# Order of TensorE's work in each slot of a fused attention and ternary feed-forward layer on one core

## The diff under test

TensorE issues in each slot the maximum pair, the score pair, both up fills where they are due, the sums, and then the small products. The first of the two halves of the sums that open a group of heads is done one slot later, together with the second. The small products and the engines' parts that feed or read them stand at other slots. Of the four squares of the feed-forward layer GpSimd does two, and ScalarE runs a Gelu of one column ahead of its wait for the up fills. The high part of q and k is copied from the FP32 values in SBUF instead of from PSUM. Two VectorE instructions take other forms. Left out of the diff below are the declarations and one moved statistics step.

```diff
@@ -38,7 +38,7 @@
 
 FIRST, LAST = -104, UNITS * (B - 1) + 98
 SETUP = -56
-U0, U1 = 71, 72
+U0 = 72
 
 
 def due(n, offset):
@@ -68,12 +68,12 @@
     for n in range(FIRST, LAST):
         if max_at(n):
             order.append(("max",) + max_at(n))
-        if due(n, U1) is not None:
-            order.append(("up", due(n, U1), 1))
         if score_at(n):
             order.append(("score",) + score_at(n))
         if due(n, U0) is not None:
             order.append(("up", due(n, U0), 0))
+        if due(n, U0) is not None:
+            order.append(("up", due(n, U0), 1))
     return order
 
 
...
@@ -276,10 +277,10 @@
                         rest_of_setup()
                 if due(n, -74) is not None:
                     xn_store(due(n, -74))
-                if due(n, -60) is not None:
-                    parts_out(due(n, -60), 0, Q_PART)
-                if due(n, -56) is not None:
-                    parts_out(due(n, -56), 1, K_PART)
+                if due(n, -61) is not None:
+                    parts_out(due(n, -61), 0, Q_PART)
+                if due(n, -58) is not None:
+                    parts_out(due(n, -58), 1, K_PART)
                 if due(n, -32) is not None:
                     rows_in(due(n, -32))
                 if due(n, -6) is not None:
@@ -445,7 +446,8 @@
 
             def square_sums(b):
                 take_misc(sm["ssq_copied"], b + 1)
-                wait(pe, sm["h2_done"], FT * (b + 1))
+                wait(pe, sm["h2_done"], 2 * (b + 1))
+                wait(pe, sm["h2p_done"], 2 * (b + 1))
                 blocks = h2[:, :, :].rearrange("p f (t g r) -> p f g t r", t=T, g=4)
                 for f in range(FT):
                     for g in range(4):
@@ -456,36 +458,38 @@
             def slot(n):
                 if max_at(n):
                     max_unit(*max_at(n))
-                if due(n, U1) is not None:
-                    up_fill(due(n, U1), 1)
-                late = step_at(n) and step_at(n)[1] % (STEPS // 2) == 0 and step_at(n)[2] == 0
-                if step_at(n) and not late:
-                    sum_step(*step_at(n))
-                if due(n, -74) is not None:
-                    xn_transpose(due(n, -74))
-                if due(n, -70) is not None:
-                    q_project(due(n, -70))
-                if due(n, -68) is not None:
-                    k_project(due(n, -68))
-                if due(n, -66) is not None:
-                    v_project(due(n, -66))
+                if score_at(n):
+                    score_unit(*score_at(n))
+                if due(n, U0) is not None:
+                    up_fill(due(n, U0), 0)
+                if due(n, U0) is not None:
+                    up_fill(due(n, U0), 1)
+                if step_at(n):
+                    b, w, half = step_at(n)
+                    if w % (STEPS // 2):
+                        sum_step(b, w, half)
+                    elif half == 1:
+                        sum_step(b, w, 0)
+                        sum_step(b, w, 1)
+                if due(n, -73) is not None:
+                    xn_transpose(due(n, -73))
+                if due(n, -69) is not None:
+                    q_project(due(n, -69))
+                if due(n, -67) is not None:
+                    k_project(due(n, -67))
+                if due(n, -65) is not None:
+                    v_project(due(n, -65))
                 if due(n, -7) is not None:
                     shift_transpose(due(n, -7), 0)
                 if due(n, 9) is not None:
                     shift_transpose(due(n, 9), 1)
-                if due(n, 69) is not None:
-                    xr_transpose(due(n, 69))
-                for t, at in enumerate((75, 76, 78, 79)):
+                if due(n, 70) is not None:
+                    xr_transpose(due(n, 70))
+                for t, at in enumerate((75, 77, 78, 80)):
                     if due(n, at) is not None:
                         down(due(n, at), t)
-                if due(n, 80) is not None:
-                    square_sums(due(n, 80))
-                if score_at(n):
-                    score_unit(*score_at(n))
-                if late:
-                    sum_step(*step_at(n))
-                if due(n, U0) is not None:
-                    up_fill(due(n, U0), 0)
+                if due(n, 82) is not None:
+                    square_sums(due(n, 82))
                 if n == SETUP:
                     setup_ff()
 
@@ -542,25 +546,16 @@
                     wait(act, sm["xrT_ready"], b)
                 normalise(xr, y[b % 2], rs["c"], half, "xr_done")
 
-            def q_high(b):
-                wait(act, sm["q_ready"], b + 1)
+            def whole(b, n):
+                wait(act, sm[("q_ready", "k_ready")[n]], b + 1)
+                wait(act, sm["low_done"], 2 * b - 1 + n)
+                nc.scalar.activation(qk[:, n, :], misc[:, :], ACT.Identity, bias=bias[:, n:n + 1], scale=1.0
+                                     ).then_inc(sm[("q_copied", "k_copied")[n]], 1)
+
+            def high(b, n):
+                wait(act, sm[("q_copied", "k_copied")[n]], b + 1)
                 wait(act, sm["parts_stored"], 12 * DMA * b)
-                nc.scalar.activation(parts[:, 0, 0, :], misc[:, :], ACT.Identity, bias=bias[:, 0:1], scale=1.0)
-
-            def q_whole(b):
-                wait(act, sm["low_done"], 2 * b - 1)
-                nc.scalar.activation(qk[:, 0, :], misc[:, :], ACT.Identity, bias=bias[:, 0:1], scale=1.0
-                                     ).then_inc(sm["q_copied"], 1)
-
-            def k_high(b):
-                wait(act, sm["k_ready"], b + 1)
-                wait(act, sm["parts_stored"], 12 * DMA * b)
-                nc.scalar.activation(parts[:, 0, 1, :], misc[:, :], ACT.Identity, bias=bias[:, 1:2], scale=1.0)
-
-            def k_whole(b):
-                wait(act, sm["low_done"], 2 * b)
-                nc.scalar.activation(qk[:, 1, :], misc[:, :], ACT.Identity, bias=bias[:, 1:2], scale=1.0
-                                     ).then_inc(sm["k_copied"], 1)
+                nc.scalar.copy(parts[:, 0, n, :], qk[:, n, :]).then_inc(sm["high_done"], 1)
 
             def copy_values(b):
                 wait(act, sm["v_placed"], b + 1)
@@ -581,7 +576,8 @@
 
             def gelu(b):
                 wait(act, sm["t_ready"], b)
-                wait(act, sm["h2_done"], FT * b)
+                wait(act, sm["h2p_done"], 2 * b)
+                nc.scalar.activation(warm[:, :], ones[:, 0:1], ACT.Gelu)
                 for n in range(2):
                     wait(act, sm["up_ready"], 2 * b + n + 1)
                     nc.scalar.activation(hT[:, 2 * n:2 * n + 2, :], ring_of("up", b, n)[:, :, :], ACT.Gelu
@@ -611,14 +607,12 @@
                 for half, at in enumerate((-76, -75)):
                     if due(n, at) is not None:
                         norm_x(due(n, at), half)
-                if due(n, -70) is not None:
-                    q_high(due(n, -70))
-                if due(n, -69) is not None:
-                    q_whole(due(n, -69))
-                if due(n, -68) is not None:
-                    k_high(due(n, -68))
-                if due(n, -67) is not None:
-                    k_whole(due(n, -67))
+                for which, at in enumerate((-69, -67)):
+                    if due(n, at) is not None:
+                        whole(due(n, at), which)
+                for which, at in enumerate((-68, -66)):
+                    if due(n, at) is not None:
+                        high(due(n, at), which)
                 if due(n, -67) == 0:
                     setup_bv()
                 if due(n, -14) is not None:
@@ -638,11 +632,11 @@
                         norm_c(due(n, at), half)
                 if due(n, 70) is not None:
                     xr_copy(due(n, 70))
-                for f, at in enumerate((73, 74, 75, 78)):
+                for f, at in ((0, 74), (2, 75)):
                     if due(n, at) is not None:
                         square(due(n, at), f)
-                if due(n, 79) is not None:
-                    t_copy(due(n, 79))
+                if due(n, 80) is not None:
+                    t_copy(due(n, 80))
                 if n == SETUP:
                     setup_ff()
 
@@ -736,7 +730,8 @@
             def split_shift(b, g):
                 wait(dve, sm["max_done"], UNITS * b + UNITS // 2 * (g + 1))
                 wait(dve, sm["shift_ready"], 2 * b + g - 1)
-                nc.vector.tensor_copy(shift[g][:, 0], neg_max[:, 8 * g:8 * g + 8, :]).then_inc(sm["shift_hi"], 1)
+                nc.vector.tensor_tensor(shift[g][:, 0], neg_max[:, 8 * g:8 * g + 8, :], neg_max[:, 8 * g:8 * g + 8, :],
+                                        ALU.max).then_inc(sm["shift_hi"], 1)
                 wait(dve, sm["shift_hi"], 2 * b + g + 1)
                 nc.vector.tensor_tensor(shift[g][:, 1], neg_max[:, 8 * g:8 * g + 8, :], shift[g][:, 0],
                                         ALU.subtract).then_inc(sm["shift_lo"], 1)
```

(51 more changed lines are left out.)

## The program it belongs to

```python
def _L0_attn_ref(embedded, Wq, bq, Wk, bk, Wv, bv, gamma, beta):
    ...
    q = embedded @ Wq.T + bq
    k = embedded @ Wk.T + bk
    v = embedded @ Wv.T + bv
    ...
    qk = jnp.einsum('bhqd,bhkd->bhqk', q, k)
    qk = jnp.where(jnp.isnan(qk), -jnp.inf, qk)
    qk = qk / jnp.float32(np.sqrt(s))
    p = jax.nn.softmax(qk, axis=-1)
    p = jnp.where(jnp.isnan(p), 0.0, p)
    v = jnp.where(jnp.isnan(v), 0.0, v)
    mask = jnp.triu(jnp.ones((s, s), dtype=p.dtype), k=0)
    p = p * mask
    z = jnp.einsum('bhqk,bhkd->bhqd', p, v)
    ...
    x = embedded + z
    ...
    out = (x - mu) * jax.lax.rsqrt(var + LN_EPS) * gamma + beta
    return out

def _ternary_linear(x, w):
    alpha = jnp.mean(jnp.abs(w))
    w_t = jnp.sign(w) * (jnp.abs(w) > 0.5 * alpha).astype(w.dtype)
    w_q = w + jax.lax.stop_gradient(w_t - w)
    d = x.shape[-1]
    rms = jnp.sqrt(jnp.sum(x * x, axis=-1, keepdims=True)) / jnp.sqrt(jnp.asarray(d, x.dtype))
    x_norm = x / (rms + EPS)
    return jnp.einsum('bsd,fd->bsf', x_norm, w_q)

# the feed-forward layer
h = jax.nn.gelu(_ternary_linear(x, w_up), approximate=False)
return _ternary_linear(h, w_down)

# the layer
x = x + _layernorm(_L0_attn_ref(_layernorm(x, axis=-1), ...), axis=-1)
x = x + _layernorm(_L0_ffn_ref(_layernorm(x, axis=-1), L0_ffn_w_up, L0_ffn_w_down), axis=-1)
return x
```

## Where the time went without the edit

| | before |
|---|---|
| time, median of 3 runs | 1129.62 us (1124.18 to 1134.43) |
| time of the profiled execution | 1124.26 us |
| span of the profiled execution | 1122.5 us |
| TensorE matmul, busy | 905.8 us, 81% |
| VectorE, busy | 826.7 us, 74% |
| ScalarE, busy | 776.5 us, 69% |
| GpSimd, busy | 616.5 us, 55% |
| row maximum (L696), x512 | 614.7 us, mean 1215 ns |
| exponential (L603), x512 | 519.2 us, mean 1023 ns |

### Its profile

How to read it: one execution, slowest core, us unless ns; L and a number is a source line. 1 busy time by engine, 2 the same in 40 slices (tenths; PEclk the granted TensorE clock), 3 DMA queues, 4 the chain that set the end, 5 groups by cost and what they waited for, 6 DMA issues and landing times.

```text
span 1122.5 us, 24412 instructions
## 1 busy us (share of the span) xinstructions
PE 905.8 (81%) x9197; PEld 349.0 (31%) x9197; DVE 826.7 (74%) x1489; ACT 776.5 (69%) x1059; POOL 616.5 (55%) x1185
## 2 busy tenths in 40 slices
PE   3357888888989888888889888888988888898844
PEld 1112222332323232332324233332323233333322
DVE  2498897787786878788786878878787878786221
ACT  2115767877777777777777777776877777777842
POOL 6414364665665555656564555656565565454642
PEclk9998999999999999999999999999999999999976
DMA  3525151506142241605142151605134060401000
GB/s 109 84 77 123 31 124 31 124 22 134 29 78 68 59 105 30 133 22 111 37 87 75 44 120 31 133 21 100 45 73 92 21 134 12 78 3 30 21 1 19
DMA packets 100645, 74.91 MB, mean 67 GB/s; under 512 B 8488, under 2 KB 100392, under 8 KB 100520
## 3 DMA queue, kind: packets, MB, share of 16 engines
q1 hardware_dynamic: 100528, 73.36, 30.2%
HBM read 39.19 MB, written 34.08 MB: 65 GB/s over the span
## 4 chain that ended last, share of the span: by engine, by line
PE 43%; ACT 19%; DVE 17%; issue 14%; DMA 3%; POOL 3%; SPq 1%; ACTq 0%; POOLq 0%; DVEq 0%
DVE neg_max L696 11%; ACT probs L603 8%; PE ring L340 8%; PE sums L380 6%; PE misc L441 6%; PE ring L364 6%; PE ring L354 4%; PE sums L391 3%; PE sums L385 2%; DMA k_rows<-part_dram 2%; ACT xr L517 2%; PE misc L397 2%; ACT a_out L517 2%; PE misc L414 2%; PE misc L425 2%
## 5 line engine op out<-in xcount | busy, mean ns | idle before, releaser
L696 DVE TENSOR_REDUCE neg_max<-ring 128x2 f32<-128x1024 f32 x512 | 614.7, 1215 | 180.0 <-PE ring L354 178.4
L603 ACT ACTIVATE probs<-ring 128x1024 f32<-128x1024 f32 x512 | 519.2, 1023 | 220.4 <-PE ring L340 215.7
L890 POOL TENSOR_SCALAR_AFFINE_SELECT diag<-probs 128x256 f32<-128x256 f32 x512 | 209.8, 410 | 384.6 <-ACT probs L603 383.9
L354 PE MATMUL ring<-k_rows,q_rows 48*128 48x512 bf16 x1024 | 201.2, 391 | 33.8 <-ACT probs L603 21.4
L340 PE MATMUL ring<-q_rows,k_rows 50*128 50x512 bf16 x1024 | 200.3, 388 | 26.6 <-DVE neg_max L696 24.4
L380 PE MATMUL sums<-probs,v_one 128*32 128x512 f32 (+3 forms) x2048 | 191.8, 446 | 8.6 <-issue 4.1
L391 PE MATMUL sums<-probs,v_one 128*32 128x128 f32 (+2 forms) x1536 | 119.6, 383 | 0.0
L340 PEld LDWEIGHTS ring<-q_rows,k_rows 50*128 50x128 bf16 x1024 | 49.1, 93 | 194.4 <-issue 91.2
L385 PE MATMUL sums<-diag,v_only 128*32 128x128 f32 x2048 | 107.7, 282 | 1.4 <-POOL diag L890 1.4
L354 PEld LDWEIGHTS ring<-k_rows,q_rows 48*128 48x128 bf16 x1024 | 49.8, 94 | 119.5 <-ACT probs L603 64.3
L441 PE MATMUL misc<-downT,hT 128*128 128x128 f32 x512 | 72.5, 286 | 4.2 <-ACT hT L587 3.0
(11 more groups left out here) (116 smaller groups left out, 1001.2 us busy)
## 6 DMA issues: line engine op xcount, KB each, us to landing
part_dram<-parts SPq DMA_DIRECT2D x192, 128.0 KB, 2.4
q_rows<-part_dram SPq DMA_DIRECT2D x32, 384.0 KB, 6.0
k_rows<-part_dram SPq DMA_DIRECT2D x32, 384.0 KB, 9.7
x_in<-in_L_attn_embedded_dram SPq DMA_DIRECT2D x16, 256.0 KB, 3.1
xn_dram<-xn SPq DMA_DIRECT2D x16, 256.0 KB, 2.4
xn_res<-xn_dram SPq DMA_DIRECT2D x16, 256.0 KB, 3.1
x_res<-in_L_attn_embedded_dram SPq DMA_DIRECT2D x16, 256.0 KB, 2.8
out_dram<-o_sb SPq DMA_DIRECT2D x16, 256.0 KB, 9.4
```

What stands on the lines that cost most here:

```text
L354: last = nc.tensor.matmul(ring_of("max", b, u)[:, hp, :], q_rows[b % 2][r:r + ROWS, pair, qt * P:(qt + 1) * P], k_rows[b % 2][r:r + ROWS, ...
L603: nc.scalar.activation(probs[s % RING][:, :, :], ring_of("score", b, s)[:, :, :], ACT.Exp, scale=INV_SQRT_S).then_inc(sm["exp_done"], 1)
L696: nc.vector.tensor_reduce(neg_max[:, 2 * (u // T):2 * (u // T) + 2, u % T], ring_of("max", b, u)[:, :, :], AX_X, ALU.max, negate=True).the ...
L890: nc.gpsimd.affine_select(out=diag[s % RING][:, :, :], in_=probs[s % RING][:, :, kt * P:(kt + 1) * P], compare_op=ALU.is_ge, fill=0.0, bas ...
```

## On the chip

The kernel now needs 4.2% less time.

The changed kernel takes 1081.95 us (median, 1081.31 to 1082.64) against 1128.94 us for the kernel before (median of four runs, three of which are in the table above): a ratio of 0.9582, 95% interval 0.9538 to 0.9627. The span of the profiled execution is 1080.4 us.

The account below looks back on a forecast made before the run. The prediction took TensorE as the nearest to full, with only its idle time to win: 1129.6 - 55 (small products) + 24 (score pair on VectorE) - 16 (maximum pair on ScalarE) = 1083 us, range 1050 to 1125.

Parts of the forecast that it names:

- TensorE as the limit, and its idle time as the purse: Steady stretch: TensorE is nearest to full, 569.28 us busy of 660.00, so only its idle time, about 90 us, can be won.
- 55 of 68 us of waits gone at five small products: TensorE's xr and xn transposes, k and v projections, sums of squares: issued later than their producers, they lose 55 of 68 us.
- The price of the new order: Score pair straight behind the maximum pair: its waits on VectorE, 24.4 us, about double, adding 24 us.
- The waits of the maximum pair on ScalarE: TensorE's maximum pair: its waits on ScalarE, 21.4 us in 45 times, should fall by about 16 us.
- Nothing counted for ScalarE's relief: Two of four squares leave ScalarE and the Gelu table loads early; ScalarE isn't the limit, so no gain was counted.
- The way to the slower side: Score pair waits 0.3 us for VectorE in two thirds of 512 slots: 1153 us; slower by over 1% had chance 0.10.
- The 16 us that it adds for the two up fills back to back: Back-to-back Gelu fills leave VectorE without a maximum for 1 us more in each of 16 batches, on the slower side.

## Looking back

### Why the prediction was right, and which of its terms were not

The main cause of the measured outcome: TensorE no longer stands still at the small products. The waits at all of them and at the up fills, added up from TensorE's waits, fell from 118.7 us to 38.9 us, by 80 us. That the new slots do this without the new order is shown by the changed kernel with the score pair and the up fills put back behind the products: these waits were 39.1 us and the kernel took 1055.27 us. Of the 80 us, 41 us came back as waits of the score and maximum pairs (54.5 us before, 95.3 after, all on VectorE and ScalarE), and the sums' waits fell by another 8 us (8.5 to 0.6; the profile puts 4.1 of the 8.5 down to no engine). So TensorE's recorded waits fell by 80 - 41 + 8 = 47 us. Between the same two traces the span fell by 42.1 us (1122.5 to 1080.4), while TensorE's busy time rose by 2.4 us (905.8 to 908.2): its idle time fell by 44.5 us, and the waits account for that within 3 us. Rows of before in these sums that are not shown above, then one of after:

```profile
PE ring L354 <- DVE neg_max L696: 8.7, 14, 0.9
PE misc L414 <- ACT shiftT L575: 8.1, 13, 0.6
PE ring L364 <- ACT xrT L580: 8.1, 16, 0.7
PE misc L403 <- DVE shift L741: 7.3, 14, 2.7
...
PE sums L380 <- issue: 4.1, 15, 0.3
PE sums L380 <- DVE sums_t L747: 3.7, 16, 0.3
```

```profile
PE ring L355 <- DVE neg_max L690: 8.1, 14, 0.9
```

- **TensorE as the limit, and its idle time as the purse: right.** In the same 660 us of the steady stretch TensorE's busy time rose from 569.28 to 597.89 us, and a batch went from 58.8 to 56.1 us.
- **55 of 68 us of waits gone at five small products (the transposes of xr and xn without the longest wait of each, the k and v projections, the sums of squares): right.** Taken the same way they cost 2.7 + 3.3 + 1.6 + 1.6 + 1.4 = 10.6 us after, 58 us less. The longest wait of xr, 15.6 us, which the prediction took for the start, lies at the end of the kernel; that doesn't touch the sum. Of the 68 us, 29 were waits for the normalisation that makes the input of a transpose, and 40 were waits for the reader of the product before. What the prediction did not see is that the two halves of the change both do this. With the score pair and the up fills put back behind the products, and the products at their new slots, the five cost 10.6 us; with the kernel before changed only in the place of the score pair, 13.7 us.
- **Groups left out of the sum: a missing term.** The q projection, the up fills, the transposes of the shift and the down products also waited for an engine that feeds or reads them and lost 22 us between them (9.8 to 1.8, 8.1 to 1.7, 7.3 to 1.6, 4.2 to 2.4); the sums lost the 8 us above. Those 8 us bought nothing by themselves: with the first half of the sums that open a group back in its own slot the sums waited 8.6 us again, the score pair 7 us less, and the kernel took 1082.38 us.
- **The price of the new order, "about double, plus 24 us", for the score pair's waits on VectorE: mis-sized.** They rose from 24.4 to 77.5 us, by 53 us. The waits of the maximum pair on ScalarE fell by 18 us (21.4 to 3.5), where 16 were forecast, and 6.2 us of waits of the score pair on ScalarE are new. The order as a whole was priced at 24 - 16 = 8 us of waits, and the pairs' waits rose by 41. With the score pair and the up fills put back behind the products the pairs' waits were 74.0 us instead of 95.3 and the kernel took 1055.27 us, a ratio of 0.9366 to before where the changed kernel has 0.9582, so that the order costs 24 to 27 us where the products have their slack already. The 33 us that this price was short and the 3 + 22 + 8 us that the products and the sums gave beyond the forecast cancel. That the total came out at 1083 for 1082 us is luck.
- **Nothing counted for ScalarE's relief: nearly right.** With the four squares all on ScalarE and without the early Gelu the kernel took 1088.18 us, 6 us more (9 us by the ratios).
- **The way to the slower side, 102 us of waits of the score pair on VectorE, 78 us more than before: two thirds of it happened.** They are 77.5 us, 53 us more. The 16 us that it adds for the two up fills back to back were not tried by themselves.

Why the score pair waits: it takes the buffer that the maximum pair of the slot before has filled, so the maximum must be through. In the old place two slots' sums and products lay between that maximum pair and this score pair; in the new one it is one slot's. Where VectorE has other work between two maxima, it comes too late. That VectorE's maximum is what the score pair waits for is shown by cutting it: over half of the keys only, 684 ns instead of 1214, the kernel took 1000.62 us and the score pair's waits on VectorE fell from 77.5 to 33.7 us. That such a wait is VectorE's pace and not a gap in TensorE's program is shown by filling one: with the sums that open a group issued a slot earlier, in a hole of 1.12 us, the kernel took 1082.38 us as against 1081.95, because the next score pair but one waited 0.89 us in turn and started at the same time.

The new slots are not spare in the changed kernel, though the order alone ends most waits at the products. With TensorE's small products put back to their old slots it took 1126.75 us, and all of the gain was gone. Little of this came back as waits at the products: all but the sums of squares went on without waiting. The trace of that run, 50.3 us longer than that of the changed kernel, shows three parts: 14 us more of waits at the sums of squares (1.4 to 15.7), as the ScalarE copy that they wait for stayed at its new slot; 17 us more at the score pair on VectorE (77.5 to 94.9); and 19 us more of TensorE's busy time for the same matmuls (908.2 to 927.3). In that last part lies a granted clock of 0.98 over 300 to 900 us, where the changed kernel has 1.00; what the clock alone cost was not measured by itself.

Left open: the kernel before with the new place of the score pair alone took 1104.08 us, 23 us less than the changed kernel with the products at their old slots, which has that order too. The traces show where: the latter waits 14 us more at the sums of squares and 28 us more at the score pair on VectorE, and some 15 us less elsewhere. Why the score pair waits longer there is not shown. Neither the place of the opening sums (0.4 us) nor ScalarE's relief, which goes the other way, accounts for it. Both up fills in one slot, the splitting of the shift one slot earlier on VectorE, the high parts copied from SBUF and the two VectorE instructions in other forms were not tried by themselves.

The sums of waits are also not complete. A matmul's end is modelled, so a wait shorter than a pair's modelled 0.39 us can hide under a TensorE that counts as busy. With the new place of the score pair alone, for instance, a score pair started 0.39 us behind the maximum pair (at 608.33 us after 607.94) with no wait recorded, where 0.22 us is usual. In that run the recorded waits fell by 41 us and the busy time for the same matmuls rose by 20, and the span fell by 20. With the maximum over half of the keys the busy time fell by 29 us. A change of order is therefore judged by the time of the run, and the waits say only where to look.

The Trainium skill, VectorE: DVE Perf Modes, in the section on the TRN2 errata, gives VectorE 0.96 GHz and, for an operation that reads PSUM and writes SBUF, 120 cycles plus the elements divided by the gain of a perf mode, which is taken as one here. An estimate by it for the maximum is (120 + 1024) / 0.96 = 1192 ns, and for half of it 658 ns; the traces have 1214 and 684 ns, so the page holds within 4%.

### What to carry to other kernels

An engine that runs its program in order pays for a wait with all that stands behind it: before a small product is put into the program, see which engine makes its input and which one reads the buffer ahead of it, and give that engine a slot's time, or put other work in front. One of the two may be enough: here the second remedy on top of the first cost 24 to 27 us, since it moved the score pair closer to the engine that was next in line. So price each place that a reordered instruction now waits for with the load of the engine that it waits for, and run the halves of a change one by one.

### What the runs showed of the hardware

TensorE's granted clock can fall in the middle of a busy stretch. With the small products at their old slots a wait of 1.51 us, in 2 us of which TensorE was busy for 0.49 us, was followed by stretches of 2 us at 0.75 and 0.50 of the clock (0.50 is 1.2 of 2.4 GHz) before it rose again; the two matmuls of the q projection took 1.97 us there, and 1.12 us in the changed kernel. In that kernel the score pair waits 1.31 us at the same place, TensorE is busy for 0.69 of 2 us, and the clock stays at 1.00. From 120 to 900 us, about 13 batches, the clock falls below 0.95 in a stretch of 2 us ten times with the products at their old slots and never in the changed kernel. What decides between the two is not shown.
